# First layer of a four-layer graph kernel: score rows in two column strips, and a new order of a group's work on three engines

**Profiler page.** How to read it: one execution, slowest core, us unless ns; L and a number is a source line. 1 busy time by engine, 2 the same in 40 slices (tenths; PEclk the granted TensorE clock), 3 DMA queues, 4 the chain that set the end, 5 groups by cost and what they waited for, 6 DMA issues and landing times.

```text
span 1430.7 us, 28053 instructions
## 1 busy us (share of the span) xinstructions
PE 1396.0 (98%) x9653; PEld 1188.6 (83%) x9653; DVE 1076.3 (75%) x2017; ACT 974.3 (68%) x1826; POOL 481.4 (34%) x495
## 2 busy tenths in 40 slices
PE   7999999999999999999999999999998999999998
PEld 6666689888888888888888888888887888888887
DVE  5888879667766766776667667667669898898896
ACT  6878975655566656566656566656557888888886
POOL 2668777501100101110010111001014656665654
PEclk9999999999999999999999999999999999999999
DMA  9100000000000000000000000000000000000001
GB/s 323 33 0 0 0 2 0 1 0 1 1 1 0 0 0 0 0 0 0 0 0 0 0 0 0 0 0 1 0 1 8 23 29 22 22 22 29 22 22 38
DMA packets 23087, 21.65 MB, mean 15 GB/s; under 512 B 3328, under 2 KB 22144, under 8 KB 23040
## 3 DMA queue, kind: packets, MB, share of 16 engines
q1 hardware_dynamic: 23040, 21.05, 4.5%
HBM read 12.66 MB, written 8.39 MB: 15 GB/s over the span
## 4 chain that ended last, share of the span: by engine, by line
PE 66%; issue 14%; POOL 13%; DVE 4%; ACT 2%; POOLq 0%; DVEq 0%; ACTq 0%
PE l_pH L995 18%; PE l_pR L995 18%; PE l_pZ L995 9%; POOL l_logit L1617 7%; PE l_pT L1037 6%; PE l_pT L1005 3%; PE l_pZ L788 3%; POOL x_stream L1636 2%; PE l_pW L375 1%; POOL l_low L542 1%; PE l_pT L1020 1%; DVE l_u L296 1%; PE y L771 1%; POOL rstd L160 1%; PE l_pY L771 1%
## 5 line engine op out<-in xcount | busy, mean ns | idle before, releaser
L1217 DVE TENSOR_TENSOR l_aT_lo<-l_pT,l_aT_hi 128x512 fp32r<-128x512 f32 x94 | 63.6, 690 | 120.9 <-ACT l_aT_hi L1124 120.9
L1617 POOL TENSOR_TENSOR l_logit<-l_logit,l_top 128x512 f32<-128x512 f32 x124 | 127.7, 1040 | 58.3 <-DVE l_top L1670 51.9
L157 POOL TENSOR_TENSOR l_ve<-l_mv,eps 128x4 f32<-128x4 f32 x16 | 12.6, 790 | 386.7 <-DVE l_mv L149 386.7
L157 POOL TENSOR_TENSOR l_in_ve<-l_in_mv,eps 128x4 f32<-128x4 f32 x48 | 14.4, 299 | 335.5 <-DVE l_in_mv L149 335.5
L1665 DVE TENSOR_TENSOR l_logit<-l_pS,mask 128x512 f32<-128x512 f32 x128 | 84.7, 682 | 41.8 <-PE l_pS L1404 41.7
L1132 ACT ACTIVATE l_hv<-l_pH,bh 128x512 f32<-128x512 f32 x96 | 66.2, 689 | 68.0 <-PE l_pH L995 68.0
L1138 ACT ACTIVATE l_hT_hi<-l_hT 128x512 fp32r<-128x512 f32 x64 | 39.5, 633 | 103.3 <-DVE l_hT L1233 103.3
L1551 ACT ACTIVATE l_prob<-l_logit 128x512 f32<-128x512 f32 x128 | 80.6, 630 | 31.2 <-POOL l_logit L1617 28.8
L1225 DVE TENSOR_TENSOR l_d<-l_hv,l_hT 128x1024 f32<-128x1024 f32 x48 | 59.0, 1230 | 47.6 <-ACT l_hv L1132 47.1
L1124 ACT ACTIVATE l_aT_hi<-l_pT 128x512 fp32r<-128x512 f32 x94 | 54.2, 592 | 59.6 <-PE l_pT L1037 59.6
L1037 PEld LDWEIGHTS l_pT<-adjT,l_nat 128*128 128x128 f32 x752 | 90.0, 191 | 5.4 <-issue 2.9
(11 more groups left out here) (253 smaller groups left out, 4627.0 us busy)
## 6 DMA issues: line engine op xcount, KB each, us to landing
x_stream<-in_x SPq DMA_DIRECT2D x16, 512.0 KB, 8.8
out<-x_stream SPq DMA_DIRECT2D x32, 256.0 KB, 2.2
l_raw_w<-in_L_gnn_w_w SPq DMA_DIRECT2D x3, 512.0 KB, 6.4
l_raw_u<-in_L_gnn_u_w SPq DMA_DIRECT2D x2, 256.0 KB, 7.4
l_u<-in_L_gnn_a SPq DMA_DIRECT2D x1, 256.0 KB, 4.6
W<-in_L_gnn_W SPq DMA_DIRECT2D x1, 256.0 KB, 5.1
l_L_gnn_weight<-in_L_gnn_weight SPq DMA_DIRECT2D x1, 256.0 KB, 9.0
l_L_gnn_Wq<-in_L_gnn_Wq SPq DMA_DIRECT2D x1, 256.0 KB, 6.2
```

What stands on the lines that cost most here:

```text
L1217: dve.tensor_tensor(aT[1][:, k, :], pT[k][:], aT[0][:, k, :].bitcast(F32), ALU.subtract).then_inc(a_lo_ready, 1)
L1617: pool.tensor_tensor(logit[:, r], logit[:, r], bcast(top[:, r], N), ALU.subtract).then_inc(shifted, 1)
```

**Starting point.**

| what | before |
|---|---|
| median of three runs | 1432.73 us |
| profiled execution, its time | 1432.53 us |
| profiled execution, its span | 1430.7 us |
| TensorE busy, whole span | 1396.0 us (98%) |
| row products of the first layer (L358), start of the first and the last | 12.3 and 176.6 us |
| TensorE's load of a score product (L366) waiting for rows_b, 50 to 172 us | 7.0 us, 12 times |
| exp of the minimum (L272), one group, at 119.13 us | 1.05 us |
| masked scores (L580) at 120.09 us; row maxima (L584) at 121.84 us | 0.69 us; 0.68 us |
| combine (L296, four operations) at 124.67 us | 1.65 us |
| GpSimd minimum (L542) at 126.54 us | 2.77 us |

**Computes.**

```python
h = maximum(layernorm(x), 0)
h = einsum('bnc,cf->bnf', h, W)
s1, s2 = einsum('bnf,f->bn', h, a1), einsum('bnf,f->bn', h, a2)
e = leaky_relu(s1[:, :, None] + s2[:, None, :], 0.2) * adj
att = softmax(e, axis=2)
x = x + elu(einsum('bij,bjf->bif', att, h) + beta * h)
```

**Modification.** The weights of the row products become 32 columns wide (columns 0 and 1 hold a1 and a2 folded with W, the others zero). The two chunks of the contraction are no longer added in PSUM: each goes to its own strip of 32 columns, so partitions 0 and 1 hold one half of s1 and s2 and partitions 32 and 33 the other. ScalarE takes out 64 partitions with a scale and bias column (`pick`) that is one at the right partitions, and the score product adds the halves as it contracts over 64 rows. TensorE's order in a group becomes: rows of g + 1, turned probabilities of g, tokens of g + 2, attention of g, scores and projection of g + 1. ScalarE and VectorE get new orders too; GpSimd's loop stays.

```diff
-                    last = pe.matmul(pS[0:2, :], c.wa[:, :, k], hT[p][:, k, :], start=(k == 0), stop=(k == C - 1))
+                    last = pe.matmul(pS[k * STRIP:k * STRIP + STRIP, :], c.wa[:, k, :], hT[p][:, k, :],
+                                     start=True, stop=True)
...
             def body(g, p):                      # TensorE
                 if exists(g + 1):
                     token_rows(g + 1, 1 - p)
-                if exists(g + 2):
-                    turn_tokens(g + 2, p)
                 if isinstance(g, int) and g == 0:
                     pe.wait_ge(gated_lo, len(gated))
                 turn_probs(pe, g)
+                if exists(g + 2):
+                    turn_tokens(g + 2, p)
+                attend(pe, g, p)
                 if exists(g + 1):
                     scores(g + 1)
                     project(g + 1, 1 - p)
-                attend(pe, g, p)
...
             def body(g, p):                      # ScalarE
                 if exists(g + 1):
-                    take_rows(g + 1)
+                    take_rows(g + 1, (0,))
+                take_probT(act, g)
+                if exists(g + 1):
+                    take_rows(g + 1, (1,))
+                if not isinstance(g, int) or g > 0:
+                    elu_exp(act, g - 1)
                 if exists(g + 2):
                     take_hT(g + 2, p)
                 if exists(g + 1):
                     take_scores(g + 1)
-                if not isinstance(g, int) or g > 0:
-                    elu_exp(act, g - 1)
-                take_probT(act, g)
                 if exists(g + 3):
-                    norm(g + 3, 1 - p)
+                    norm(g + 3, 1 - p, (0, 1))
...
                 if exists(g + 1):
-                    take_hw(g + 1, 1 - p)
+                    take_hw(g + 1, 1 - p, (0,))
+                if exists(g + 3):
+                    norm(g + 3, 1 - p, (2, 3))
...
+                if exists(g + 1):
                     probs(g + 1)
+                    take_hw(g + 1, 1 - p, (1,))
...
             def body(g, p, j):                   # VectorE
-                if exists(g + 1):
-                    leaky_scores(g + 1)
                 invert_totals(dve, g)
-                if exists(g + 1):
-                    mask_scores(g + 1)
                 if not isinstance(g, int) or g > 0:
                     elu(dve, g - 1)
                 if exists(g + 1):
+                    leaky_scores(g + 1)
+                    mask_scores(g + 1)
                     maxima(g + 1)
+                combine(dve, g, p)
                 if not isinstance(g, int) or g > 0:
                     residual(dve, g - 1)
-                combine(dve, g, p)
...
-        c.wa = sb("wa", [128, 2, C])
+        c.wa = sb("wa", [128, C, STRIP])
+        c.pick = sb("pick", [2 * STRIP, 2])
```

More of the change, by code:

```diff
@@ L30 @@
 AHEAD = 4
+STRIP = 32
 EARLY = 6
@@ L198, in layer0 @@
                  (w_raw['w3'], c.w3)]
-        rows_a, rows_b = sb("rows_a", [2, TOK]), sb("rows_b", [2, TOK])
+        rows_a, rows_b = sb("rows_a", [2 * STRIP, TOK]), sb("rows_b", [2 * STRIP, TOK])
         top, total, rtotal = sb("top", [128, GB]), sb("total", [128, GB]), sb("rtotal", [128, GB])
@@ L226, in layer0 @@
         a_wide, wa_prod, not_adj = u[:, 0:2, :], low, ex[:, 0, 0:N]
-        (adj_landed, w_landed, cleared, ident_ready, transposed, adjT_ready, mask_half, prod_ready, wa_ready) = map(sem, (
-            'adj_landed', 'w_landed', 'cleared', 'ident_ready', 'transposed', 'adjT_ready', 'mask_half', 'prod_ready',
+        (adj_landed, w_landed, cleared, ident_ready, picked, transposed, adjT_ready, mask_half, prod_ready, wa_ready) = map(sem, (
+            'adj_landed', 'w_landed', 'cleared', 'ident_ready', 'picked', 'transposed', 'adjT_ready', 'mask_half', 'prod_ready',
             'wa_ready'))
@@ L422, in tensor_program @@
             turn_tokens(0, 0)
-            pe.wait_ge(wa_ready, 1)
+            pe.wait_ge(wa_ready, 2)
             token_rows(0, 0)
@@ L431, in scalar_program, with norm @@
         def scalar_program(act):
-            def norm(g, p):
+            def norm(g, p, graphs=range(GB)):
                 act.wait_ge(norm_in.factors_ready, g + 1)
                 need(act, t_ready, (g - 1) * C)
-                for b in range(GB):
+                for b in graphs:
                     i = g * GB + b
@@ L444, in take_hT, with take_rows @@
                     act.activation(hT[p][:, k, :], pT[k][:], ACT.Copy).then_inc(hT_ready, 1)
-            def take_rows(g):
+            def take_rows(g, which=(0, 1)):
                 act.wait_ge(rows_ready, g + 1)
                 need(act, s_ready, g)
-                for rows, one, other in ((rows_a, 0, 1), (rows_b, 1, 0)):
-                    act.activation(rows[:], pS[0:2, :], ACT.Identity, scale=c.ident[0:2, one:one + 1],
-                                   bias=c.ident[0:2, other:other + 1]).then_inc(rows_taken, 1)
+                for one in which:
+                    other = 1 - one
+                    act.activation((rows_a, rows_b)[one][:], pS[0:2 * STRIP, :], ACT.Identity, scale=c.pick[:, one:one + 1],
+                                   bias=c.pick[:, other:other + 1]).then_inc(rows_taken, 1)
             def take_scores(g):
@@ L456, in take_scores, with take_hw @@
                 act.mul(leak[:].rearrange("p a b -> p (a b)"), pS[:], 0.2).then_inc(leak_ready, 1)
-            def take_hw(g, p):
+            def take_hw(g, p, halves=(0, 1)):
                 need(act, o_ready, (g - 1) * 2)
                 need(act, bhw_ready, g - 1)
-                for k in range(2):
+                for k in halves:
                     act.wait_ge(w_ready, g * 2 + k + 1)
@@ L478, in take_weights, with next_norm @@
                                    ).then_inc(gated_hi, 1)
-            def next_norm(g):
+            def next_norm(g, graphs):
                 act.wait_ge(t_ready, (G - 1 + g) * C)
                 act.wait_ge(norm_out.factors_ready, g + 1)
-                for b in range(GB):
+                for b in graphs:
                     i = g * GB + b
@@ L495, in body @@
                     take_scores(g + 1)
-                if not isinstance(g, int) or g > 0:
-                    elu_exp(act, g - 1)
-                take_probT(act, g)
                 if exists(g + 3):
-                    norm(g + 3, 1 - p)
+                    norm(g + 3, 1 - p, (0, 1))
                 elif g + 3 - G < 2:
-                    next_norm(g + 3 - G)
+                    next_norm(g + 3 - G, (0, 1))
                 if exists(g + 1):
-                    take_hw(g + 1, 1 - p)
+                    take_hw(g + 1, 1 - p, (0,))
+                if exists(g + 3):
+                    norm(g + 3, 1 - p, (2, 3))
+                elif g + 3 - G < 2:
+                    next_norm(g + 3 - G, (2, 3))
+                if exists(g + 1):
                     probs(g + 1)
+                    take_hw(g + 1, 1 - p, (1,))
                 if isinstance(g, int) and g == 1:
@@ L516, in scalar_program @@
             act.wait_ge(transposed, 1)
+            act.wait_ge(picked, 1)
             act.activation(c.adjT[:], pP[:, 0:N], ACT.Copy).then_inc(adjT_ready, 1)
@@ L560, in gpsimd_program @@
             pool.memset(c.minus[:], -1.0).then_inc(cleared, 1)
+            pool.memset(c.wa[:], 0.0).then_inc(cleared, 1)
             pool.wait_ge(cleared, 1)
@@ L563, in gpsimd_program @@
                                base=0, pattern=[[-1, N]], channel_multiplier=1).then_inc(ident_ready, 1)
-            pool.wait_ge(cleared, 4)
+            pool.wait_ge(ident_ready, 1)
+            pool.tensor_tensor(c.pick[:], c.ident[0:2 * STRIP, 0:2], c.ident[0:2 * STRIP, STRIP:STRIP + 2], ALU.add
+                               ).then_inc(picked, 1)
+            pool.wait_ge(cleared, 5)
             for g in range(AHEAD):
@@ L640, in score_weights @@
                 dve.wait_ge(prod_ready, 2)
-                dve.tensor_reduce(c.wa[:].rearrange("p a c -> p (a c)"), wa_prod[:], AX.X, ALU.add).then_inc(wa_ready, 1)
+                dve.wait_ge(cleared, 5)
+                for a in range(2):
+                    dve.tensor_reduce(c.wa[:, :, a], wa_prod[:, 2 * a:2 * a + 2, :], AX.X, ALU.add).then_inc(wa_ready, 1)
             for g in range(AHEAD):
```

**Estimate beforehand.** The prediction took a loop through four engines to set the first layer's 9.87 us group period, with VectorE's floor at 8.97; 3.54 off and 3.02 on gave 13 x 0.5 = 6.5 us, so 1425.5 us, range 1418.5 to 1433.

**Outcome.** Change in run time: +0.28%.

The changed kernel takes 1436.63 us (median of 15 runs) against 1432.35 us of the kernel before: a ratio of 1.0028, 95% interval 1.0021 to 1.0036, slower by 4.3 us. One of the changed kernel's 15 runs was in the slow state, 1598.52 us at a mean granted clock of 0.816; the ratio is of the fast runs alone. (The granted clock is the share of TensorE's full clock that a stretch or a run got.) The profiled executions have spans of 1434.9 and 1430.7 us.

The account below looks back on a forecast made before the run.

Parts of the forecast that it names:

- The loop: First layer, changed kernel: exp, hT copy, leak, masked scores, maxima, combine, GpSimd's minimum, next exp; 9.35 us per group.
- a loop that goes from exp straight to elu: Kernel before: exp, elu, maxima, residual, combine, GpSimd's minimum, next exp; terms 9.69 us, with handovers about the period.
- the 9.87 us: First layer, kernel before: one group's period, read between row products starting at 123.90 and 133.77 us.
- 3.54 off, 3.02 on: Loop: elu 1.22 and residual 2.32 off; hT copy 1.04, leak 0.60, two VectorE operations 0.69 each on; 0.5 us less.
- 9.35: First layer, changed kernel: forecast period per group in us, set by the loop, above VectorE's floor of 8.97.
- The 2.32 us: VectorE's residual in the kernel before: its term in the loop, credited as taken off by the change.
- The named way to slower: Second half of hw behind ScalarE's exponentials delays beta product and combine, residual meets GpSimd's minimum; 0.4 us in 13 groups, 1438 us.

**Why the prediction was wrong.**

The main cause of the 4.3 us: the new orders put two pairs of operations of VectorE and GpSimd side by side that hold each other up, and one of each pair lies on the loop that sets a group's period. The minimum beside the residual takes 3.54 us instead of 2.77; the mask multiply beside beta times h takes 1.48 instead of 0.69. With the beta product cut away alone the kernel took 1427.48 us, with three quarters of the residual cut away alone 1424.78 us, both faster than the kernel before (1432.3 us), and a group's period fell from 10.93 to 10.17 and 10.16 us. In the kernel before it was about 10.36 us.

**The loop was right for the changed kernel.** The prediction drew a loop from exp over the scores, maxima, combine and GpSimd's minimum to the next exp, and took elu and residual off it. The chain of waits after runs along just that loop. Putting the residual back ahead of combine made the kernel slower still, 1442.02 us, the time that the loop gives (+1.22 for the residual, -0.77 for the minimum).

**For the kernel before it was not.** There, the prediction said, the period is set by a loop that goes from exp straight to elu. By the waits between 50 and 172 us (engine, operation <- releaser: us in total, times, longest; before, then after) elu waited for exp in one group only before the change, and in 11 after it:

```profile
DVE l_ex L304 <- ACT l_ex L272: 0.8, 1, 0.8
...
DVE l_ex L305 <- ACT l_ex L273: 12.7, 11, 2.1
```

Before the change elu started right behind the mask multiply in VectorE's own order, and the mask's scores came late by another way: in the chain of waits (129.8 to 140 us), from the norm factors on GpSimd over ScalarE's copies and probabilities and the rows to the leak. This is read from one trace, and what set the 10.36 us there was not tested. So the 9.87 us from which the 3.54 were taken off was not shown to be that loop's.

**The step that failed is the sum "3.54 off, 3.02 on".** Each term was taken from a row where it stood beside something else. The mask was counted at 0.69 us and measured 1.48; the minimum was kept at 2.77 and measured 3.54. The sum was 1.56 us too low, and 9.35 + 1.56 = 10.91, against a measured 10.93; that it fits so closely is partly luck, since the 9.35 came from too low a base (below). The 2.32 us that were credited for the residual also held a collision already: it ran beside the beta product, and where no operation of GpSimd was under way when it began, it took 1.22. Moving the residual did not remove that collision. It passed it on to the mask, and the residual met the minimum instead.

**That the loops then left would let the period fall to 9.35 us was wrong too.** With both collisions cut the period was 9.96 us. The waits of that run show the leak waiting for scores that stand behind attention, and its chain runs through TensorE's attention, projection and scores: the new order of TensorE has a loop of its own near 10 us. This is read from the trace; the run that was to show it (scores ahead of attention again, 1432.04 us) made TensorE wait 1.43 us a group for the rows instead and settles nothing about it.

**The base was one group.** The period of 9.87 us was read between two row products; the next distance back (112.77 to 123.90) is 11.13, and six groups average 10.36 by their exp. This did not turn the sign.

**The strips were judged rightly.** The prediction said that they save TensorE at most half of 1.88 us and that TensorE is not the limit after. They take 1.05 us; alone they left the time at 1431.2 us, a ratio of 0.9999, and undisturbed groups at 10.25 us, against 10.28 in the kernel before.

**The named way to slower was half right.** It said that beta times h would come later and the residual would meet a stretched minimum, at 1438 us. The stretched minimum came; the late beta product did not: it started at 119.83 us behind GpSimd's own work, with no wait for h, and combine did not wait for it.

**The clock hid little of the loss.** In the two profiled executions it looks like much: the kernel before had a stretch in this layer at a granted clock of 0.69 (80 to 90 us), in which one projection took 6.64 instead of 3.72 us and which cost it about 3.4 us, and the changed kernel had none there. But it met lower clocks elsewhere. Among runs with the same mean granted clock of 0.998 the changed kernel took 1435.7 us (mean of six) and the kernel before 1430.6 (mean of two), 5.0 us apart, where the medians are 4.3 apart.

**What to carry to other kernels.**

Price a loop through several engines with each operation beside its new neighbours: before moving a VectorE operation with two SBUF inputs, look in the timeline at what GpSimd does then, and take its duration from a row in which the same pair stood side by side, or add what is left of the other one. Where the clock is full, a duration longer than the same operation's shortest row is the sign of a collision, and moving the operation can move the collision instead of removing it. Where one engine's order changes, follow the other engines' orders round for new loops, and read the period over an even number of groups, not from one and not right behind a stretch at a lower clock.

**What was not expected of the hardware.**

- VectorE and GpSimd held each other up by nearly the whole overlap, in both directions. The residual, 0.92 us of which was left when the minimum started, lengthened it by 0.77 us; the mask, started 0.97 us before the beta product ended, took 0.82 us longer. The maximum of scores and leak (L592), which reads one input from PSUM, kept 0.69 us in the middle of the same beta product, and the minimum kept 2.77 us beside the batch-norm statistics. The Trainium skill, "SBUF — State Buffer", section "Who interferes with whom", states that a VectorE instruction with two SBUF inputs contends with a GpSimd instruction that reads SBUF, that the order of issue decides which of them blocks, and that a VectorE instruction with at most one SBUF input (outside certain fast modes) does not contend. These rows agree: in both pairs the one that started later took longer.
- Two strips of 32 columns ran side by side: the four instructions of a group's row products took 1.05 us where four into the same two columns took 1.88. The Trainium skill, "TensorE: Matmul & The Clock Gate", section "Part 3: Packing small matmuls — row/col tiling", states that small matmuls at different tile positions of the array run concurrently; the trace agrees.
- A lower clock of TensorE cost the layer less than it seemed right there. With the strips alone, row products came 14.54 us apart across the stretch at 0.66 and then 9.33, while combine on VectorE kept 10.28: behind the slow stretch TensorE made up time, since it was not the limit. TensorE was busy 9.01 of 10 us in the stretch before that one, and 9.86 of 10 us before the one at 0.69 of the kernel before. What brought the clock down was not tested.
